# A graph layer with routed experts: VectorE's node work laid out anew over the chunks of edges

## The edit

Two parts. In the edge loop VectorE's steps stand at other offsets, with the work of each left as it is:

| Step | before: chunk mod 6 | after |
|---|---|---|
| `add_blocks` | 0 and 3 | 1 and 4 |
| `c_pages`, `c_ranks` | 0 | 1, ahead of the masks |
| `c_rows_bias` | 5, three chunks before `c_centre` | 2, right behind `c_centre` |
| second `c_moments` | 4 | 5 |
| `c_slots`, `c_norm` / first `c_moments` / `c_centre` / `c_sum` / `c_choose`, `c_offsets` | 0 / 1 / 2 / 3 / 4 | the same |

The counts that `c_pages` reads move from PSUM bank 6 to bank 7. In the second part the branch for more than 64 tiles of slots and the slow way now share one test at the end, and one plain loop over all pairs of tiles (`rerun_*`, one pair at a time) takes the place of the two copies of the pipelined expert loop in there.

```diff
-        after_region = banks[0:EXPERTS, 6, P:P + 2]
+        after_region = banks[0:EXPERTS, 7, P + 2:P + 4]
...
-            PLACE, COPY_WINDOW, ADD_BLOCK = 5, 4, 6
+            PLACE, COPY_WINDOW, ADD_BLOCK = 5, 4, 7
...
+            def rerun_vector(dve):
+                with dve.Fori(0, ALL_PAIRS) as u:
+                    dve.wait_ge(rows_landed[0], (u + MAIN + 1) * 16)
...
-                dve.scalar_tensor_tensor(out=more_f[:, :], in0=banks[:, 1, P:P + 1], scalar=float(MAIN * RING), in1=c_buf.clean[:, :],
-                                         op0=ALU.is_gt, op1=ALU.mult).then_inc(experts_known, 1)
+                dve.scalar_tensor_tensor(out=fits_f[:, :], in0=banks[:, 1, P:P + 1], scalar=float(MAIN * RING), in1=c_buf.clean[:, :],
+                                         op0=ALU.is_le, op1=ALU.mult).then_inc(experts_known, 1)
                 dve.wait_ge(experts_known, 2 * (again + 1))
-                link(dve.tensor_copy(more_i[:, :], more_f[:, :]))
+                link(dve.tensor_scalar(rare_i[:, :], fits_f[:, :], -1.0, 1.0, ALU.mult, ALU.add))
...
+                        b = batch_at(n, 13)
+                        if b is not None:
+                            c_pages(dve, b)
+                            c_ranks(dve, b, b)
                         s = supertile_at(n, -1)
                         if s is not None and s >= 1:
                             make_mask(s)
...
-                        b = batch_at(n, 12)
-                        if b is not None:
-                            c_pages(dve, b)
                         b = batch_at(n, 18)
                         if b is not None:
                             c_slots(dve, b, b)
-                        b = batch_at(n, 12)
-                        if b is not None:
-                            c_ranks(dve, b, b)
                         b = batch_at(n, 6)
                         if b is not None:
                             c_norm(dve, b, b)
-                        b = batch_at(n, -1)
-                        if b is not None:
-                            c_rows_bias(dve, b)
...
                             c_centre(dve, b, b)
+                            c_rows_bias(dve, b)
...
-                        b = batch_at(n, 4)
-                        if b is not None:
-                            c_moments(dve, b, b, 1)
                         b = batch_at(n, 16)
                         if b is not None:
                             c_offsets(dve, b)
+                        b = batch_at(n, 5)
+                        if b is not None:
+                            c_moments(dve, b, b, 1)
...
-            more = nc.values_load(more_i[0:1, 0:1], min_val=0, max_val=1)
-            with nc.If(more):
...
-            any_missed = nc.values_load(miss_i[0:1, 0:1], min_val=0, max_val=1)
...
-            with nc.If(any_missed):
...
+            rare = nc.values_load(rare_i[0:1, 0:1], min_val=0, max_val=1)
+            with nc.If(rare):
+                any_missed = nc.values_load(miss_i[0:1, 0:1], min_val=0, max_val=1)
+                with nc.If(any_missed):
...
```

More of the change, by code:

```diff
@@ L942, in program @@
             b1_pairs = sb_b("b1_pairs", [P, SLOT_TILES // 2])
-            more_f = sb_b("more_f", [P, 1])
-            more_i = sb_b("more_i", [P, 1], I32)
+            fits_f = sb_b("fits_f", [P, 1])
+            rare_i = sb_b("rare_i", [P, 1], I32)
             d_steps = sem("d_steps")
@@ L1137, in run_vector, with rerun_sync, rerun_pool @@
                     add_result(end - 1, q)
+            PAIRS_DONE = MAIN * HALF
+            ALL_PAIRS = ITERS * HALF
+            def rerun_sync(sp):
+                with sp.Fori(0, ALL_PAIRS) as u:
+                    sp.wait_ge(result_made, u + PAIRS_DONE)
+                    sp.dma_start(slot_rows[:, 0:2, :], slot_tiles[:, bass.ds(u * 2, 2), :]).then_inc(rows_landed[0], 16)
+            def rerun_pool(pool):
+                with pool.Fori(0, ALL_PAIRS) as u:
+                    pool.wait_ge(result_made, u + PAIRS_DONE + 1)
+                    pool.sem_inc(tick, 1)
+                    for a in range(2):
+                        pool.indirect_dma_start(out, bass.IndirectOffsetOnAxis(ap=node[:, a:a + 1], axis=0), result[:, a, :], None,
+                                                bounds_check=NT * P - 1, oob_is_err=False).then_inc(result_stored[0], 16)
+                pool.wait_ge(result_stored[0], 64 * MAIN + 32 * ALL_PAIRS)
@@ new lines, in rerun_tensor @@
+            def rerun_tensor(pe):
+                with pe.Fori(0, ALL_PAIRS) as u:
+                    pe.wait_ge(slots_normed, u + PAIRS_DONE + 1)
+                    pe.wait_ge(slots_t_made, u + PAIRS_DONE)
+                    for a in range(2):
+                        for k in range(KC):
+                            cols = slice(k * P, (k + 1) * P)
+                            ins = pe.transpose(banks[:, 0, a * D + k * P:a * D + (k + 1) * P], slot_xf[:, 0, a, cols], ident[:, :])
+                    ins.then_inc(slots_turned, 1)
+                    pe.wait_ge(slots_t_made, u + PAIRS_DONE + 1)
+                    pe.wait_ge(weights_picked, u + PAIRS_DONE + 1)
+                    pe.wait_ge(hidden_t_made, u + PAIRS_DONE)
+                    for k in range(KC):
+                        for a in range(2):
+                            ins = pe.matmul(banks[a * HID:(a + 1) * HID, 2, 0:P], weights[:, 0, a, k * HID:(k + 1) * HID],
+                                            slot_xt[:, 0, a, k * P:(k + 1) * P], start=(k == 0), stop=(k == KC - 1))
+                    ins.then_inc(hidden_summed, 1)
+                    pe.wait_ge(result_made, u + PAIRS_DONE)
+                    pe.wait_ge(chosen_spread, u + PAIRS_DONE + 1)
+                    for a in range(2):
+                        rows = slice(a * HID, (a + 1) * HID)
+                        pe.matmul(banks[:, 4 + a, 0:D], chosen_rows[rows, 0, :], b2_split[rows, :], start=True, stop=False)
+                    pe.wait_ge(hidden_t_made, u + PAIRS_DONE + 1)
+                    for a in range(2):
+                        rows = slice(a * HID, (a + 1) * HID)
+                        ins = pe.matmul(banks[:, 4 + a, 0:D], hidden_t[rows, 0, :], weights[rows, 0, a, KC * HID:PICK], start=False, stop=True)
+                    ins.then_inc(result_summed, 1)
@@ new lines, in rerun_scalar @@
+            def rerun_scalar(act):
+                with act.Fori(0, ALL_PAIRS) as u:
+                    act.wait_ge(result_summed, u + PAIRS_DONE)
+                    for a in range(2):
+                        expert = act.value_load(tile_expert[0:1, bass.ds(u * 2 + a, 1)], min_val=0, max_val=EXPERTS - 1)
+                        ins = act.copy(weights[:, 0, a, :], packs[:, bass.ds(expert, 1), :])
+                    ins.then_inc(weights_picked, 1)
+                    act.wait_ge(slots_turned, u + PAIRS_DONE + 1)
+                    act.wait_ge(hidden_summed, u + PAIRS_DONE)
+                    act.copy(slot_xt[:, 0, :, :], banks[:, 0, :].rearrange("p (a d) -> p a d", a=2)).then_inc(slots_t_made, 1)
+                    act.wait_ge(hidden_summed, u + PAIRS_DONE + 1)
+                    act.activation(hidden_t[:, 0, :], banks[:, 2, 0:P], ACT.Relu,
+                                   bias=b1_pairs[:, bass.ds(u, 1)]).then_inc(hidden_t_made, 1)
@@ new lines, in rerun_vector @@
+            def rerun_vector(dve):
+                with dve.Fori(0, ALL_PAIRS) as u:
+                    dve.wait_ge(rows_landed[0], (u + MAIN + 1) * 16)
+                    dve.wait_ge(slots_turned, u + PAIRS_DONE)
+                    for a in range(2):
+                        ins = dve.tensor_scalar(slot_xf[:, 0, a, :], slot_rows[:, a, 0:D], slot_rows[:, a, MEAN:MEAN + 1],
+                                                slot_rows[:, a, RSTD:RSTD + 1], ALU.subtract, ALU.mult)
+                    ins.then_inc(slots_normed, 1)
+                    dve.wait_ge(result_summed, u + PAIRS_DONE)
+                    dve.tensor_scalar(chosen_rows[:, 0, :], ones[:, :], chosen_pairs[:, bass.ds(u, 1)], None,
+                                      ALU.mult).then_inc(chosen_spread, 1)
+                    dve.wait_ge(result_summed, u + PAIRS_DONE + 1)
+                    dve.wait_ge(result_stored[0], u * 32 + 64 * MAIN)
+                    dve.tensor_copy(node[:, 0:2], slot_rows[:, 0:2, NODE])
+                    dve.scalar_tensor_tensor(out=result[:, 0:2, :], in0=banks[:, 4:6, 0:D], scalar=0.0, in1=slot_rows[:, 0:2, 0:D],
+                                             op0=ALU.max, op1=ALU.add).then_inc(result_made, 1)
@@ L2157, in program @@
             tile_done_g = sem("tile_done_g")
-            with nc.If(any_missed):
[L2162 to L2233, removed]
-                                dve.tensor_tensor(block_b, block_b, banks[:, 1:2, 0:D], ALU.add).then_inc(acc_g, 1)
-                            dve.wait_ge(acc_g, (u + 1) * NT)
-                            dve.sem_inc(tile_done_g, 1)
```

(174 more changed lines are left out.)

## The program it belongs to

```python
xn = layernorm(x)
# edges: product of the source's row and of the attributes, silu, sum by target
msgs = silu(concatenate([xn[src], edge_attr]) @ W + b)
gnn = layernorm(segment_sum(msgs, dst, n_nodes), 1e-3) * gamma + beta
# linear attention of 8 heads: k and v normed, dots = k^T v, out = q dots / n
mix = (q @ einsum("nd,ne->de", norm(k), norm(v)) / n) @ Wout.T + bout
x = x + gnn + mix
# each node goes to one expert of 32
xf = layernorm(x)
idx = argmax(xf @ router_w.T + router_b)
h = relu(xf @ W1[idx] + b1[idx])
return x + relu(h @ W2[idx] + b2[idx])
```

## Baseline

| What | Value |
|---|---|
| Median of three runs | 1253.29 us |
| The profiled execution, its span | 1252.52 us, 1250.6 us |
| PE, DVE, ACT, POOL busy | 85%, 68%, 57%, 73% of the span |
| 600 to 700 us: PE, DVE, ACT, POOL busy | 72.04, 69.10, 40.88, 75.92 us |
| 900 to 1000 us: PE, DVE, ACT, POOL busy | 88.63, 82.42, 46.36, 76.33 us |
| PE's granted clock there | 0.84 and 0.74 of full speed |

### One profiled run, no edit

One profiled execution on the slowest core, in us unless ns is written; L12 is line 12 of the kernel. 1 busy time (PEld: TensorE's weight loads), 2 busy tenths in 40 slices (PEclk: granted clock), 3 DMA queues, 4 the chain that ended last, 5 costly groups with the idle time before them and its releaser, 6 DMA issues.

```text
span 1250.6 us, 20792 instructions
## 1 busy us (share of the span) xinstructions
PE 1062.4 (85%) x6821; PEld 628.8 (50%) x6821; DVE 852.6 (68%) x2140; ACT 716.1 (57%) x998; POOL 916.7 (73%) x962
## 2 busy tenths in 40 slices
PE   7998999988999999996677897787898887863882
PEld 6874444444545545453344555455555554543551
DVE  5786777765666566565576777777788878884762
ACT  2245888877888878893244444444444444411872
POOL 7777777777777777777777777777777777752675
PEclk8997999999999999998888778888777778765997
DMA  9996666665555665555655555555555555468561
GB/s 297 371 328 189 174 176 196 175 169 164 166 165 170 181 175 171 162 144 175 160 144 156 162 146 153 156 152 156 155 151 154 152 154 159 156 167 211 182 193 39
DMA packets 145258, 219.04 MB, mean 175 GB/s; under 512 B 23333, under 2 KB 114733, under 8 KB 145152
## 3 DMA queue, kind: packets, MB, share of 16 engines
q0 software_dynamic: 45376, 122.14, 33.0%
q1 hardware_dynamic: 99776, 95.58, 27.6%
HBM read 181.19 MB, written 38.41 MB: 176 GB/s over the span
## 4 chain that ended last, share of the span: by engine, by line
PE 31%; POOL 30%; DVE 19%; issue 14%; DMA 4%; DVEq 0%; SPq 0%; POOLq 0%; ACT 0%; ACTq 0%
POOL msg L1321 28%; PE banks L1392 8%; PE banks L1497 4%; DVE msg L1637 4%; PE banks L1420 4%; PE banks L1429 4%; PE banks L1443 3%; POOL out L985 1%; DVE c_stats L515 1%; DMA out<-msg,node 1%; PE banks L1398 1%; DMA msg<-y_dram,src_i 1%; DVE node_work L581 1%; DVE node_work L563 1%; PE banks L1486 1%
## 5 line engine op out<-in xcount | busy, mean ns | idle before, releaser
L1321 POOL DMA_INDIRECT msg<-y_dram,src_i x778 | 750.2, 964 | 238.3 <-issue 234.0
L1637 DVE TENSOR_TENSOR msg<-msg,banks 128x1024 f32<-128x1024 f32 x210 | 255.9, 1219 | 223.3 <-DMA msg<-y_dram,src_i 114.1
L1984 ACT ACTIVATE msg<-msg 128x1024 f32<-128x1024 f32 x210 | 222.0, 1057 | 286.3 <-DVE msg L1637 283.3
L1392 PE MATMUL banks<-w_edge,attr_sb 64*128 64x256 f32 x1680 | 276.2, 453 | 118.0 <-DVE msg L1637 117.7
L1392 PEld LDWEIGHTS banks<-w_edge,attr_sb 64*128 64x128 f32 x1680 | 166.2, 210 | 210.0 <-issue 97.3
L1443 PE MATMUL banks<-node_rows 128*128 128x512 f32 x392 | 191.3, 610 | 0.0
L1420 PE MATMUL banks<-msg,mask 128*32 128x256 f32 x1680 | 152.9, 440 | 0.0
L1443 PEld LDWEIGHTS banks<-node_rows 128*128 128x128 f32 x392 | 69.7, 191 | 75.6 <-issue 71.6
L1984 ACT ACT_TABLE_LOAD x79 | 101.4, 1283 | 1.4
L1429 PE MATMUL banks<-window,place_mask 128*128 128x256 f32 x280 | 89.0, 447 | 0.0
L985 POOL DMA_INDIRECT out<-msg,node x64 | 63.7, 996 | 32.2 <-issue 16.5
(11 more groups left out here) (240 smaller groups left out, 1494.0 us busy)
## 6 DMA issues: line engine op xcount, KB each, us to landing
attr_sb<-in_attr SPq DMA_DIRECT2D x140, 192.0 KB
msg<-y_dram,src_i POOLq DMA_INDIRECT x778
sorted_in<-empty_row SPq DMA_DIRECT2D x16, 650.0 KB
msg<-sorted_in SPq DMA_DIRECT2D x16, 520.0 KB, 4.1
node_rows<-xt_dram SPq DMA_DIRECT2D x49, 128.0 KB, 4.3
y_dram<-msg SPq DMA_DIRECT2D x12, 512.0 KB, 6.8
xt_dram<-acc SPq DMA_DIRECT2D x12, 512.0 KB, 8.8
node_work<-xt_dram SPq DMA_DIRECT2D x15, 384.0 KB, 3.7
```

The costliest lines, as they stand in the source:

```text
L1321: pool.indirect_dma_start(msg[:, c, g, :], None, y_dram, bass.IndirectOffsetOnAxis(ap=src_i[:, n * GROUPS + g:n * GROUPS + g + 1], axis=0) ...
L1392: ins = pe.matmul(banks[:, a, g * D:(g + 1) * D], attr_sb[rows, s % 2, k, g, :], w_edge[rows, :], start=True, stop=not last_kept)
L1637: dve.tensor_tensor(m, m, banks[:, 0:2, :], ALU.add).then_inc(msg_added, 1)
L1984: act.activation(msg[:, c, :, :], msg[:, c, :, :], ACT.Silu).then_inc(silu_done, 1)
```

## On the chip

The edit saved 1.0% of the run time.

The changed kernel takes 1239.55 us, the median of four runs from 1237.54 to 1241.1, against 1252.49 us for the kernel before on the same chip: a ratio of 0.9895, 95% interval 0.9876 to 0.9914, faster by about 13 us, 1%. The profiled execution has a span of 1236.9 us, where that of before has 1250.6.

The account below looks back on a forecast made before the run. VectorE and TensorE, lagging behind GpSimd's gathers in the node batches, were taken as the bound. Half of 3.1 us of waits a cycle, some 1.5 us, gave 20 us over 13 cycles, 14 taken: 1239 us, range 1229 to 1252.

Parts of the forecast that it names:

- the sum: VectorE's three listed waits in the node batches, 3.1 us a cycle; half expected back, some 1.5 us a cycle.
- the 14 that were forecast: Gain expected from the moved steps: 14 us, taken out of 20 us over the 13 cycles in which lag builds.
- a lag behind the gathers: Node batches: VectorE and TensorE take 30.7 us a cycle, GpSimd 30.6 or less; 28 us of lag could be recovered.
- a cap by them: Node batches: the cycle drops to GpSimd's own gather pace, at most 30.6 us for six chunks, where the change stops paying.
- the three listed waits: VectorE, 340 us or 11 cycles: 16.5 us for placed windows, 10.2 for rows of x, 7.9 for page counts.
- what comes next: Node batches: TensorE, over 80% busy and in step with VectorE, becomes the next wait, so half the waits come back.
- the shorter rare part: End of the kernel, skipped on these inputs: at most one more microsecond gained.
- The feared case: Later pages and ranks make TensorE wait before turning the next batch: each cycle 0.4 us longer, 1259 us; chance of slower 0.09.

## Review

### Why the prediction was right, and which steps of it were wrong

The forecast of 1239 us, in a range of 1229 to 1252, met 1239.55 us, but partly by luck: the move of the pages and ranks alone is worth some 20 us, far more than its share of the sum, and the other moves together cost about 8, where the sum had a gain for them too. The two errors made up for each other: with all the offsets and the old end the kernel takes 1241.68 us, 12 us less, near the 14 that were forecast for them.

**Right: a lag behind the gathers, and a cap by them.** It said that in the node batches VectorE and TensorE fall behind GpSimd's gathers, that this lag is what can be won, and that the gain stops when the gathers set the pace. The last `add_products` starts 34.8 us behind the last gather before the change and 13.3 us after it. With 62 of the 778 gathers left out the kernel before gains 4.6 us (1249.49 us), the changed one 22.9 us (1216.68 us). So before the change VectorE and TensorE set the pace of the batches, after it GpSimd does.

**Wrong: what each wait is worth.** It added the three listed waits, 16.5 us for the placed windows, 10.2 us for the rows of x and 7.9 us for the page counts, and took half of the sum, 1.5 us for each six chunks. Measured, six chunks went from 31.22 to 30.23 us, and to 29.21 with only the pages and ranks moved. The main cause of the measured gain is the last move alone: with only the pages and ranks one chunk later, and their counts in the other PSUM bank, the kernel takes 1233.63 us, some 20 us less (ratio 0.9843, 0.9811 to 0.9876). With only `add_blocks` moved it takes 1256.48 us (1.0018), with only the bias moved 1254.57 us (0.9998). VectorE's slots, ranks and norm, 3.8 us, stood behind the page counts, and TensorE makes these last in its longest stretch. Taking away a wait ahead of that point only let VectorE arrive there earlier and wait longer: when `add_blocks` no longer waited, the wait for the counts grew from 7.9 to 28.6 us. With only the bias moved the time came back at the next waits for TensorE, for the windows (16.5 to 20.0 us) and for the products of the attributes (4.4 to 16.9 us). The step from the add of the chunk with the page counts, one in six, to the next add fell from 8.48 to 5.91 us with the pages moved, and stayed at 8.37 and 8.89 us with the other two. Part of this is no wait at all: in two such steps at the same granted clock, 1.00, one with only the bias moved took 7.57 us and one with only the pages moved 5.33, and 1.1 of the 2.24 us were VectorE work that had left the step (6.14 against 5.05 us busy).

**Wrong: what comes next.** It halved the sum because TensorE would be the next wait. From 760 to 1100 us of the changed kernel VectorE waits 34.2 us for gathers and 4.3 us for TensorE.

**Missed: other moves cost gathers.** With the offsets as a whole the last gather starts at 1066.6 us, with the pages alone at 1061.4, and the lag is the same, 13.8 and 13.3 us. Once the gathers are the pace, that is time: 1241.68 against 1233.63 us. Of the 8.3 us between the two profiled spans, 5.2 are the later last gather, and 2.8 are the scatters behind it, which wait 4.2 us for slots in place of 1.4. The bias's addition, 0.95 us with two inputs in SBUF, now follows another such series directly, and a gather that starts then takes 2.0 us in place of 0.95; with the bias at its old place the longest gather after 700 us took 1.6 to 1.7 us. From 700 us on, the gathers' time over 0.947 us each sums to 11.1 to 11.8 us in the three traces of kernels with all gathers and the bias in one piece at its new place, and to 6.1 to 8.5 us in the five with it at the old one, and their last gathers start at 1066.3 to 1070.1 and at 1060.0 to 1064.7 us. That fits the 5.2 us, though the pages and `add_blocks` moved without the bias were not run; why the scatters wait 2.8 us longer for slots is open. The Trainium skill (SBUF — State Buffer, "SBUF: two separate sides") says that a VectorE instruction with two SBUF inputs and a GpSimd instruction that reads SBUF share a pair of ports as an exclusive lock, held for the whole instruction. The trace agrees, as far as it shows: the gather reads its row numbers from SBUF, and ended 0.82 us after the two-input instruction both when that took 0.95 us and when it was a series of 1.09 us.

**Wrong in size: the end.** It gave the shorter rare part at most 1 us. Alone it takes 1250.97 us (0.997, 0.9953 to 0.9987), 3 us less, and the stretch behind the last store falls from 7.5 to 2.6 us. With one test and one long loop kept in the skipped part 6.3 us are left. Packets of instructions are still fetched there, though the skipped code is never run: seven in the last 9 us before, six with the one long loop, none after.

**The feared case did not come.** TensorE was to wait for the later pages before it turns the next batch. From 760 to 1060 us the only waits of TensorE that are listed for the changed kernel are for `add_products`.

**A rival that has a share: TensorE's clock.** It was granted at 0.78 of full speed from 760 to 1060 us before, at 0.88 after the change and at 0.87 with only the pages moved; the same four placing matmuls take 2.08 us at the lower of its two levels, 1.2 GHz, and 1.13 us at the higher, 2.4 GHz. It is not enough by itself: with only `add_blocks` moved it was granted at 0.84 and the kernel was no faster. And the order of the steps counts at an equal clock: at 1.00 the 7.57 and 5.33 us above, and at 0.84 one step of 8.58 us with only the bias moved and one of 6.08 us with only the pages moved. But a step with only `add_blocks` moved took 5.61 us at 1.00, early in the batches, and 8.78 us later at 0.82. How much of the 20 us comes back by the clock, once the waits are gone, was not separated.

### What to carry to other kernels

When waits of one engine follow each other in front of the same work, the list of waits splits one delay between them: find the one that ends last on the engine that makes them wait, and move that one; the size listed for it said little here. Ask next what sets the pace once the delay is gone, here the gathers, and whether anything else in the change costs that engine. A change of several moves is worth taking apart even when it wins: here one of them won some 20 us and the whole 13.

### What the runs showed of the hardware

- A gather that started beside the bias's addition, VectorE work with two inputs in SBUF, was held until the work ended, and cutting it into three instructions with no wait between them didn't let the gather in: 2.02 us with one instruction of 0.95 us, 2.15 us with three of 1.09 us together, against 0.95 us undisturbed.
- Code behind a branch that is not taken cost time at the end of the kernel: 7.5 us behind the last store with two tests and two long loops in the skipped part, 6.3 us with one test and one long loop, 2.6 us with one test and a short loop, with 7, 6 and 0 packets of instructions in the last 9 us.
- GpSimd issued its gathers at 0.95 us of work and 0.30 us between two, so at 1.25 us each, in every kernel where nothing held them.
